# Moving the direct tiles' selection from VectorE to ScalarE, with the edge weights multiplied onto the gathered rows

### Which function is being tuned?

```python
# x: (12500, 64); src, dst, etype: 200000 edges, dst sorted; norm: one weight per edge; 64 relations
W = jnp.einsum('rb,bio->rio', comp, basis)
msg = node_feats[src] * norm
seg = etype.astype(jnp.int32) * N + dst
s = jax.ops.segment_sum(msg, seg, num_segments=R * N).reshape(R, N, -1)
h = jax.nn.relu(jnp.einsum('rni,rio->no', s, W) + bias)
res = jax.nn.relu(node_feats @ res_w.T + res_b)
y = h + res
mean, var = jnp.mean(y, axis=0), jnp.var(y, axis=0)
gnn = (y - mean) * jax.lax.rsqrt(var + BN_EPS) * gamma + beta
return _layernorm(x + gnn, axis=-1)
```

### What was edited?

ScalarE makes each direct tile's selection in two passes: the square of key column minus the edge's key, then relu of one minus that square, which is one where they are equal and zero elsewhere. The keys are whole numbers; VectorE makes them with the sign turned, so that they can be the bias. The selection no longer holds the edge weight: VectorE multiplies the weights onto the two tiles' rows of x before TensorE reads them. ScalarE's selection runs two pairs ahead. Two more buffers and two more semaphores are used.

```diff
@@ -158,6 +158,8 @@
         select = y_stage[:, 2048:3072].rearrange("p (s k n) -> p s k n", s=2, k=GROUP)
         pair_select = y_stage[:, 4608:6656].rearrange("p (s j c) -> p s j c", s=2, j=PAIR)
         direct_x = y_stage[:, 4096:4608].rearrange("p (q c) -> p q c", q=QUADS)
+        key_squares = y_stage[:, 6656:7680].rearrange("p (j c) -> p j c", j=PAIR)
+        weighed_x = y_stage[:, 7680:7936].rearrange("p (s c) -> p s c", s=2)
         z_buf = y_stage[:, 0:6 * BANK].rearrange("p (s n) -> p s n", s=ZS)
         squares = y_stage[:, 6 * BANK:8 * BANK].rearrange("p (s n) -> p s n", s=2)
 
@@ -215,6 +217,7 @@
         combine = sb("combine", [P, F], f32)
         ones = sb("ones", [F, P], f32)
         eps_col = sb("eps_col", [P, 1], f32)
+        one_col = sb("one_col", [P, 1], f32)
         shift_mean = sb("shift_mean", [P, 1], f32)
         deviation = sb("deviation", [P, ZS, 2, K8], f32)
 
@@ -236,6 +239,8 @@
         direct_stored = [sem(f"direct_stored_{s}") for s in range(RING)]
         direct_loaded = [sem(f"direct_loaded_{q}") for q in range(QUADS)]
         pair_selected = sem("pair_selected")
+        keys_squared = sem("keys_squared")
+        pair_weighed = sem("pair_weighed")
         pairs_summed = sem("pairs_summed")
         pairs_evacuated = sem("pairs_evacuated")
         transformed = sem("transformed")
@@ -384,7 +389,8 @@
             nc.gpsimd.memset(identity[:, :], 0.0).then_inc(constants, 1)
             nc.gpsimd.memset(ones[:, :], 1.0).then_inc(constants, 1)
             nc.gpsimd.memset(eps_col[:, :], BN_EPS).then_inc(constants, 1)
-            pool.wait_ge(constants, 7)
+            nc.gpsimd.memset(one_col[:, :], 1.0).then_inc(constants, 1)
+            pool.wait_ge(constants, 8)
 
             nc.gpsimd.affine_select(out=identity[:, :], in_=identity[:, :], compare_op=ALU.not_equal, fill=1.0,
                                     base=0, pattern=[[-1, F]], channel_multiplier=1).then_inc(constants, 1)
@@ -516,7 +522,7 @@
             def sum_pair(n, i, q):
 
                 pe.wait_ge(pair_selected, n + 1)
-                pe.wait_ge(direct_loaded[q], 16 * (i + 1))
+                pe.wait_ge(pair_weighed, n + 1)
                 wait(pe, pairs_evacuated, n - 1)
                 bank = (QUADS + q % 2) * BANK
                 half = KEYS // 2
@@ -524,7 +530,7 @@
                     for parity in range(2):
                         last = nc.tensor.matmul(
                             psum[parity * F:(parity + 1) * F, bank + j * half:bank + (j + 1) * half],
-                            direct_x[:, q, j * F:(j + 1) * F],
+                            weighed_x[:, q % 2, j * F:(j + 1) * F],
                             pair_select[:, q % 2, j, parity * half:(parity + 1) * half],
                             start=True, stop=True)
                 last.then_inc(pairs_summed, 1)
@@ -549,7 +555,7 @@
                                  start=True, stop=True).then_inc(res_product, 1)
 
             pe.wait_ge(s_resw, 16)
-            pe.wait_ge(constants, 9)
+            pe.wait_ge(constants, 10)
             group_span, direct_span = modes(pe)
             with pe.If((group_span < WINDOW) & (direct_span < NARROW)):
                 def both(i):
@@ -699,8 +705,21 @@
 
             group_span, direct_span = modes(act)
             with act.If((group_span < WINDOW) & (direct_span < NARROW)):
+                act.wait_ge(constants, 10)
+                table_stored(act)
+
+                def select_pair(n, q):
+                    wait(act, pair_selected, n)
+                    for j in range(PAIR):
+                        nc.scalar.activation(key_squares[:, j, :], key_iota[:, :], ACT.Square,
+                                             bias=direct_key[:, bass.ds(n * PAIR + j, 1)]).then_inc(keys_squared, 1)
+                    for j in range(PAIR):
+                        act.wait_ge(keys_squared, n * PAIR + j + 1)
+                        last = nc.scalar.activation(pair_select[:, q % 2, j, :], key_squares[:, j, :], ACT.Relu,
+                                                    bias=one_col[:, :], scale=-1.0)
+                    last.then_inc(pair_selected, 1)
+
                 def evacuate_pair(n, i, q):
-                    act.wait_ge(pairs_summed, n + 1)
                     if q == 0:
 
                         wait(act, transformed, i)
@@ -711,16 +730,26 @@
                         psum[:, bank:bank + BANK].rearrange("p (j r n) -> p r j n", j=PAIR, n=NARROW),
                     ).then_inc(pairs_evacuated, 1)
 
-                def pairs(i):
+                def pairs(i, last=False):
 
                     for q in range(QUADS):
-                        evacuate_pair(QUADS * i + q, i, q)
+                        n = QUADS * i + q
+                        more = not (last and q >= 2)
+                        act.wait_ge(pairs_summed, n + 1)
+                        if q == 0 and more:
+                            select_pair(n + 2, q)
+                        evacuate_pair(n, i, q)
+                        if q > 0 and more:
+                            select_pair(n + 2, q)
                         if q == 1 and not (isinstance(i, int) and i == 0):
                             evacuate_res(i)
 
+                select_pair(0, 0)
+                select_pair(1, 1)
                 pairs(0)
-                with act.Fori(1, TURNS) as i:
+                with act.Fori(1, TURNS - 1) as i:
                     pairs(i)
+                pairs(TURNS - 1, last=True)
             with act.Else():
                 with act.Fori(1, TURNS) as i:
                     evacuate_res(i)
@@ -839,11 +868,11 @@
                 table_turn(i)
 
             dve.wait_ge(bases_loaded, 64)
-            nc.vector.tensor_tensor(relative[:, :], dst_key[:, 0:DIRECT_TILES], direct_base_row[:, :],
+            nc.vector.tensor_tensor(relative[:, :], direct_base_row[:, :], dst_key[:, 0:DIRECT_TILES],
                                     ALU.subtract).then_inc(keys_made, 1)
             dve.wait_ge(keys_made, 1)
             nc.vector.scalar_tensor_tensor(out=direct_key[:, :], in0=relative[:, :], scalar=float(RELS),
-                                           in1=direct_key[:, :], op0=ALU.mult, op1=ALU.add).then_inc(keys_made, 1)
+                                           in1=direct_key[:, :], op0=ALU.mult, op1=ALU.subtract).then_inc(keys_made, 1)
             whole = dst_key[:, 0:GROUPS * GROUP].rearrange("p (g k) -> p g k", k=GROUP)
             bases = base_row[:, :].unsqueeze(2).broadcast_to([P, GROUPS, GROUP])
             nc.vector.tensor_tensor(whole, whole, bases, ALU.subtract).then_inc(keys_made, 1)
@@ -899,7 +928,7 @@
 
 
             dve.sem_inc(sum_free, QUADS)
-            dve.wait_ge(constants, 9)
+            dve.wait_ge(constants, 10)
             dve.wait_ge(s_weight, 16)
             group_span, direct_span = modes(dve)
 
@@ -924,15 +953,14 @@
                 nc.vector.tensor_tensor(window, window, psum[0:F, q * BANK:q * BANK + WINDOW],
                                         ALU.add).then_inc(sum_free, 1)
 
-            def select_pair(n, q, j):
-                t = n * PAIR + j
-                if j == 0:
-                    wait(dve, pairs_summed, n - 1)
-                last = nc.vector.tensor_scalar(pair_select[:, q % 2, j, :], key_iota[:, :],
-                                               direct_key[:, bass.ds(t, 1)], weight[:, bass.ds(t, 1)],
-                                               ALU.is_equal, ALU.mult)
-                if j == PAIR - 1:
-                    last.then_inc(pair_selected, 1)
+            def weigh_pair(n, i, q):
+                dve.wait_ge(direct_loaded[q], 16 * (i + 1))
+                wait(dve, pairs_summed, n - 1)
+                nc.vector.tensor_tensor(
+                    weighed_x[:, q % 2, :].rearrange("p (j f) -> p j f", j=PAIR),
+                    direct_x[:, q, :].rearrange("p (j f) -> p j f", j=PAIR),
+                    weight[:, bass.ds(n * PAIR, PAIR)].unsqueeze(2).broadcast_to([P, PAIR, F]),
+                    ALU.mult).then_inc(pair_weighed, 1)
 
             def add_direct(i, j, base):
 
@@ -997,9 +1025,8 @@
 
                             dve.wait_ge(sum_free, n + QUADS)
                         add(0)
-                        select_pair(n, q, 0)
+                        weigh_pair(n, i, q)
                         add(1)
-                        select_pair(n, q, 1)
                         add(2)
                         selection(g + 1, (q + 1) % 2)
                         if q == 0:
@@ -1031,8 +1058,7 @@
                             for j in range(DIRECT_PER_TURN):
                                 add_direct(i - 1, j, direct_bases[j])
                         for p in ((0,), (1,), (2, 3), ())[q]:
-                            for j in range(PAIR):
-                                select_pair(QUADS * i + p, p, j)
+                            weigh_pair(QUADS * i + p, i, p)
                         selection(g + 1, (q + 1) % 2)
 
```

### What does the profiler show before the change?

The page is one execution under the profiler, slowest core; times in us unless marked ns, Lnnn a source line. Parts: engine busy times, 40 slices in busy tenths (PEclk is TensorE's granted clock), DMA queues, the critical chain, the costliest instruction groups (busy, mean ns, idle before and its releaser), DMA issues.

```text
span 2067.6 us, 39264 instructions
## 1 busy us (share of the span) xinstructions
PE 1583.0 (77%) x11264; PEld 1021.3 (49%) x11264; DVE 1116.0 (54%) x3224; ACT 400.7 (19%) x560; POOL 1546.2 (75%) x1581
## 2 busy tenths in 40 slices
PE   5898999999983767787777777677777767677775
PEld 3333433333331556566666655555565555455555
DVE  5756766566652454545444455554555454555556
ACT  4332333333331111111111111111111111111112
POOL 7777777777777777777777777777777777777771
PEclk8999999999997789777777798988887989988888
DMA  9999999999997111111111111111111111111111
GB/s 339 348 398 393 399 395 398 399 394 394 387 391 269 41 40 39 39 38 38 39 37 40 37 40 37 38 37 37 38 37 39 36 39 36 38 37 38 37 36 65
DMA packets 163357, 308.10 MB, mean 149 GB/s; under 512 B 38532, under 2 KB 85579, under 8 KB 162989
## 3 DMA queue, kind: packets, MB, share of 16 engines
q1 hardware_dynamic: 111969, 255.67, 31.9%
q0 software_dynamic: 50016, 51.30, 12.1%
q10 hardware_dynamic: 1338, 0.79, 0.1%
HBM read 81.84 MB, written 225.77 MB: 149 GB/s over the span
## 4 chain that ended last, share of the span: by engine, by line
POOL 61%; issue 27%; PE 4%; DVE 3%; DMA 2%; SPq 2%; ACT 0%; POOLq 0%; DVEq 0%
POOL gathered_rows L447 44%; POOL h_arena L405 18%; SPq L333 2%; DMA message_table<-y_stage 1%; PE psum L622 1%; DMA row_index<-src_cols 1%; PE psum L539 1%; PE psum L487 1%; PE psum L488 0%; PE psum L489 0%; SPq L338 0%; DMA x_direct<-h_arena 0%; DVE h_arena L797 0%; DMA gathered_rows<-message_table,row_index 0%; DVE w_lowhigh L799 0%
## 5 line engine op out<-in xcount | busy, mean ns | idle before, releaser
L447 POOL DMA_INDIRECT gathered_rows<-message_table,row_index x1043 | 1034.3, 992 | 317.9 <-issue 317.3
L502 PE MATMUL psum<-y_stage,gathered_rows 128*64 128x128 f32 x2086 | 429.8, 317 | 382.3 <-DMA gathered_rows<-message_table,row_index 345.2
L405 POOL DMA_INDIRECT h_arena<-x_rows,direct_src x520 | 503.1, 968 | 158.8 <-issue 156.9
L502 PEld LDWEIGHTS psum<-y_stage,gathered_rows 128*64 128x64 f32 x2086 | 248.3, 151 | 585.0 <-DMA gathered_rows<-message_table,row_index 483.4
L709 ACT COPY y_stage<-psum 128x512 f32<-128x512 f32 x260 | 152.2, 585 | 1200.8 <-PE psum L539 671.4
L525 PE MATMUL psum<-y_stage 128*64 128x256 f32 x2080 | 359.8, 438 | 0.8 <-DVE y_stage L931 0.8
L924 DVE TENSOR_TENSOR h_arena<-h_arena,psum 64x128 f32 x261 | 73.0, 280 | 530.9 <-PE psum L502 528.8
L487 PE MATMUL psum<-w_lowhigh,x_hl 128*128 128x512 bf16 x784 | 300.4, 383 | 68.0 <-DVE x_hl L815 30.4
L833 DVE COPY y_stage<-psum 128x1024 f32<-128x1024 f32 x196 | 239.8, 1225 | 195.7 <-DMA message_table<-y_stage 122.7
L539 PE MATMUL psum<-y_stage,w_pairs 128*64 128x64 f32 x4160 | 335.2, 254 | 0.7 <-ACT y_stage L709 0.7
L539 PEld LDWEIGHTS psum<-y_stage,w_pairs 128*64 128x64 f32 x4160 | 333.8, 169 | 1.1 <-ACT y_stage L709 1.1
(11 more groups left out here) (85 smaller groups left out, 397.9 us busy)
## 6 DMA issues: line engine op xcount, KB each, us to landing
message_table<-y_stage SPq DMA_DIRECT2D x392, 512.0 KB, 6.0
gathered_rows<-message_table,row_index POOLq DMA_INDIRECT x1043, 2.4
x_direct<-h_arena SPq DMA_DIRECT2D x104, 160.0 KB, 5.7
y_stage<-x_direct SPq DMA_DIRECT2D x260, 64.0 KB, 1.9
h_arena<-x_rows,direct_src POOLq DMA_INDIRECT x520
xT<-x2T SPq DMA_DIRECT2D x1, 6144.0 KB, 30.1
out<-y_stage SPq DMA_DIRECT2D x12, 256.0 KB, 2.0
h_arena<-basis SPq DMA_DIRECT2D x1, 2048.0 KB, 8.2
```

The costliest lines, as they stand in the source:

```text
L405: pool.indirect_dma_start(out=direct_rows[:, s, k, :], out_offset=None, in_=x_rows, in_offset=bass.IndirectOffsetOnAxis(ap=direct_src[:, t ...
L447: pool.indirect_dma_start(out=gathered_rows[0:rows, slot, :], out_offset=None, in_=table, in_offset=bass.IndirectOffsetOnAxis(ap=row_index ...
L502: last = nc.tensor.matmul(psum[0:F, q * BANK:q * BANK + width], gathered_rows[0:rows, slot, :], rhs(k, rows), start=(k == 0), stop=(k == t ...
```

### How fast was the old version?

| | |
|---|---|
| time of the profiled execution | 2069.36 us |
| its span in the trace | 2067.6 us |
| POOL busy | 1546.2 us (75%) |
| PE busy | 1583.0 us (77%) |
| DVE busy | 1116.0 us (54%) |
| ACT busy | 400.7 us (19%) |
| chain that ended last | POOL 61%, issue 27%, PE 4%, DVE 3% |

### What was expected?

GpSimd's 1,043 gathers were taken to bound the kernel: 1352 us in sum against about 1303 undisturbed, some 49 us excess. Three quarters of it, 36 us, would go, giving 2029 us, range 2017 to 2048.

### What happened to the run time?

Faster: a run takes 1.7% less time than it did.

The changed kernel took 2030.61 us (median, 2029.11 to 2031.78) against 2065.47 before; the ratio is 0.983, 95% interval 0.9815 to 0.9846. In the traces the span fell from 2067.6 to 2029.9 us, by 37.7.

A forecast was written before the change was run, and what follows sets the result against it.

The forecast's parts named there:

- The pace and its bound: After the table is stored, GpSimd's 1,043 gathers set the pace: 1.25 us each undisturbed, about 1303 of 1352 us, excess some 49.
- key selections broken up by other work: On VectorE, beside key selections interrupted by other work, gathers were said to keep their undisturbed 0.94 us.
- How much would go: In GpSimd's long gathers, three quarters of the some 49 us excess was to go: 36 us, none of it given back.
- VectorE's unbroken run: VectorE's selections without a pause, beside which gathers were long: from 2.1 to about 1.4 us, with statistics 2.5 to 1.8.
- ScalarE's passes: Four 128x512 passes per pair on ScalarE at 585 ns each; with copies and residual 12.1 us of a turn of 20.
- The multiply by the weights: One 128x128 multiply on VectorE replaces the 554 ns key selections, at most 340 ns; its load was started a turn before.
- The tail: From the last gather at 1997.6 us to the end: stays but for about 1 us of selections.
- The way to the other side: Two-pass selection queued before ScalarE's evacuation holds TensorE's pair sums and gathers: 65 us back, about 2094 us; slower overall 0.04.
- The rival that VectorE's time alone matters: Raised in the follow-ups: any busy VectorE, whatever the operation's form, delays GpSimd's gathers; with two-input window selections 2030 us; no chance given.

### Why was the prediction right?

**The main cause.** GpSimd's gathers of table rows set the pace, and some of them were held up while VectorE made its key selections. The change took those selections away from VectorE, and the 1,043 gathers got 36.0 us shorter (1034.3 to 998.3 us busy) while the span got 37.7 us shorter. With the key selections left out altogether (and the direct tiles' weights with them), and nothing given to any engine in their place, the kernel took 2024.61 us against 2063.86 for the kernel before: the gain needs nothing but their absence from VectorE. Eight kernels show that everything went through the gathers ("spare" operations are added on VectorE and write what nobody reads; the old form of a selection has one tensor input):

| kernel | gathers busy, us | span, us | difference, us |
|---|---|---|---|
| before | 1034.3 | 2067.6 | 1033.3 |
| changed | 998.3 | 2029.9 | 1031.6 |
| key selections on VectorE, two tensor inputs | 1152.4 | 2186.6 | 1034.2 |
| changed, spare key selections, old form | 1021.4 | 2054.6 | 1033.2 |
| changed, spare key selections, two tensor inputs | 1131.2 | 2164.3 | 1033.1 |
| changed, window selections with two tensor inputs | 1036.7 | 2068.6 | 1031.9 |
| changed, spare reductions | 1026.2 | 2059.4 | 1033.2 |
| before, without key selections | 990.0 | 2023.4 | 1033.4 |

Over a range of 163 us, the span is the gathers' busy time plus 1033 us, give or take 1.5.

**The pace and its bound.** The prediction read that GpSimd waited for nothing but its own issue (0.6 us for TensorE in 800), that a free gather costs 0.94 us and 0.30 of issue, and that 1,043 of them had 49 us in excess. All held: counted over the gathers longer than 0.98 us, the excess above 0.945 each was 49.2 us, and after the change 12.5. It also read that gathers kept 0.94 us beside key selections broken up by other work. That held for most and not for all: beside the runs of VectorE with selections but neither statistics nor residual, 55 of 372 gathers were longer, with 10.0 us of the 44.8 us between 700 and 1960 us.

**How much would go.** It said three quarters of the excess, 36 us; it was 36.0 in the trace and 34.9 between the medians (2065.47 less 2030.61). The mechanism behind that share was only partly right. It took the length of VectorE's unbroken run as the measure, from 2.5 to 1.8 us with the statistics. The place was well chosen: 28.9 of the 44.8 us were beside these runs, in which VectorE goes from the statistics of a stretch of finished columns straight on to its selections. But length is not the whole measure. These are the runs of six kernels that hold the statistics, each counted from the statistics to its end, with the excess of the gathers beside them, 700 to 1960 us:

| kernel, what follows the statistics | run, us | gathers | excess, us |
|---|---|---|---|
| before, without key selections: window selections | 1.44 | 83 | 0.6 |
| changed: multiply, window selections | 1.69 | 93 | 8.2 |
| changed, window selections with two tensor inputs: multiply, window selections | 1.67 | 75 | 40.1 |
| before: key selections, window selections | 2.38 | 87 | 28.9 |
| changed, spare key selections, old form: multiply, key selections, window selections | 2.63 | 114 | 17.8 |
| changed, spare reductions: multiply, reductions, window selections | 2.83 | 124 | 19.9 |

In the old form the cost rose with the run up to 2.38 us, and was less at 2.63. At 1.7 us the operations with two tensor inputs cost five times as much as those with one, and the run with reductions, the longest, cost less than that of the kernel before. Where a gather starts counts too. In the kernel before, 0.2 us after their start, some 210 gathers had a key selection running and 35 us of excess, 214 a window selection and 8, and the 530 with VectorE idle had none. That count is no rule: with spare key selections of two tensor inputs, 69 gathers had the short multiply running there, and 32.9 us of excess. So the size came out partly by luck. With two reductions in the place of the key selections taken away, the kernel took 2060.76 us, and most of the gain was lost.

**ScalarE's passes.** The prediction took the four passes of a pair at 585 ns each, from a copy of the size, and so ScalarE at 12.1 us of a turn; the passes took 717 and 710. A turn of ScalarE is thus four pairs with their copies and the residual's pass, 4 x (2 x 717 + 2 x 710 + 582) + 408 ns, which is 14.2 us and not 12.1, still under the 20 us of sixteen gathers. With the key selections taken from VectorE and nothing given to ScalarE the kernel took 2024.61 us, ratio 0.9811 to the kernel before, against 0.983 for the change: the new work was hidden.

**The multiply by the weights.** Bounded by 340 ns, it took 287. The prediction had nothing given back. The excess after the change is 12.5 us, that without key selections and multiply 5.1: up to 7.4 us may be the multiply's, which was not tried by itself.

**The tail.** The prediction had it begin at 1997.6 us, as the last gather. That is only where the chain leaves the gathers; the last of them started at 2016.5. The step held even so: from the last gather's end the span went on for 50.1 us before and 49.2 after, close to the 1 us of selections that it named.

**The way to the other side.** It was that the selection in two passes, queued before the evacuation, would hold TensorE and through it the gathers. It did not: GpSimd waited 0.6 us for TensorE in 800 us, as before.

**The rival that VectorE's time alone matters.** With the window selections in an operation with two tensor inputs, VectorE's operations were no longer (343 ns against 353), yet gathers took 994 ns against 957 and the kernel 2068.26 us. So the kind of operation counts, and VectorE's time alone is not the measure. The Trainium skill (SBUF — State Buffer, Who interferes with whom) states that VectorE and GpSimd share one pair of SBUF ports, that tensor_scalar can take it in a two-port mode, that an operation with two SBUF inputs contends with a GpSimd instruction that reads SBUF, and that a reduction never contends. The traces agree so far: gathers were long beside selections by tensor_scalar and longer beside those with two tensor inputs (1105 ns in the mean), each gather is given its row numbers from SBUF, and gathers beside reductions kept 0.94 us. They do not settle the last rule for the time, since the kernel with spare reductions spent 27.9 us more in gathers than the changed one. The same section infers that tensor_tensor does not hold up the making of DMA descriptors; no run here has it by itself at the size of a selection. That the port is what is held was not measured by itself.

**What stays open.** How the kind of operation, the length of VectorE's run and the place of a gather's start work together, and so how much of the last 12.5 us can be had, was not taken apart. Nor was it why window selections behind reductions held gathers up so much more (some 30 us against 7). Open too is why a gather can end 0.83 us after VectorE's run did (one of 2.22 us, beside window selections with two tensor inputs).

### What carries over to other kernels?

Where GpSimd's indirect gathers set the pace, compare their mean with the length that most of them have: the excess (here 992 against 945 ns, 49 us in all) was what work on VectorE cost, although VectorE was busy for only 54% of the span. Move such work to an engine that does not disturb the gathers, as ScalarE did not here, and judge what stays by its kind, by how long a run without a pause it makes, and by where it falls against a gather's start, not by busy time alone. Added operations can cost 30 us although the gathers beside them keep their length, as the reductions did here: look at the gathers behind them too.

### What did the runs show of the hardware that was not expected?

- An operation on VectorE with two tensor inputs holds gathers up more than the fast selection with one: with spare ones running 0.2 us after the start of some 213 gathers, about 77 us of excess, 0.36 each, against 0.17 each for the 210 with a key selection of the kernel before.
- For 128 columns that form is no slower (343 ns against 353); for 512 it is (741 against 554).
- Not every operation with two tensor inputs does so: in the kernel before, the residual's addition on 64 partitions (0.42 us) ran 0.5 us after the start of 33 gathers, with 0.6 us of excess in sum.
- Reductions of 512 columns took 673 ns in the mean, and gathers with one running 0.2 us after their start stayed at 0.94 us but for about 2 us in sum over some 225.
- Beside ScalarE alone gathers are not lengthened: in the changed kernel, with ScalarE busy for 51% of the span, the 626 gathers with VectorE idle 0.2 us after their start had no excess in sum.
